# A two-layer attention kernel on eight cores: another order for the last attention periods, and squares written head by head

## The chip, the cores and the metric

The kernel runs on all eight cores of one Trainium2 chip. Each core takes two of the sixteen images and shares nothing with the others; all weights are loaded by every core. The metric is device time in microseconds of the slowest core. Engines are named as in the profile: PE (matmul), PEld (its weight loads), DVE, ACT, POOL, and SP, whose queue issues the DMAs.

## The reference

x is 16 x 14 x 14 x 192, float32. Two pre-activation attention layers are added to it, each on a group norm (32 groups) of x:

```
x = x + attention0(group_norm(x))
x = x + attention1(group_norm(x))
# attention0: q, k, v = x W + b (q and v with a rank-4 addition), 12 heads of 16 channels
#   scores = (q/4) k^T + rel_h + rel_w     (196 x 196 per head; rel_* from q and position tables)
#   out = softmax(scores) v, projected with proj_w, proj_b
# attention1: the same, but q, k and v each pass a 3 x 3 depthwise convolution and a
#   layer norm over the 16 channels of a head, q is added to the attention's output
#   before the projection, and there is no low-rank part
```

## The kernel before

**Sizes.** A core has G = 2 images, T = 196 tokens (two halves of 98), 12 heads, so 24 heads a layer. Queries and keys are stacked to 128 rows (q_aug, k_aug): three copies for a split of high and low parts, the relative-position rows, and four rows that hold the negated row maxima of four heads. These are spread from `high`, `low` and `rel` by DMA (`move`, SP's queue).

**One layer's attention** (`attention` on every engine). Heads go in pairs; two pairs, that is four heads, are a *part*, three parts an image, six parts a layer. For each head PE makes the scores (`scores`, into the two bank_a tiles in turn; the first four heads by `scores_first` into bank_b) and DVE takes the row maxima (`maxima`, `maxima_first`). PE transposes a part's maxima (`transpose_max`), ACT copies them into q_aug (`save_max`). Then PE makes the transposed scores of a pair, maxima already subtracted (`scores_t`, into the two bank_b tiles in turn), ACT takes the exponential (`softmax`) into one of four probs buffers, and PE multiplies with the values (`values`, a *quad* of four heads, into bank_c, half quad % 2). ACT copies the quad to attn (`take_attn`), DVE transposes the sums of the exponentials, inverts and transposes back (`normalise` = `take_sums` + `invert_sums`), POOL multiplies attn with it, and PE projects (`project0`, or `project_attn` in layer 1). The transposed maxima lie in bank_b0, the tile of the even pairs, so each waits for the exponential that frees it.

**What sets the order.** Every engine works in the order in which its program is written; semaphores carry the waits. PE's order within an attention is the list of `attention_steps(layer)`. `USES_A` and `USES_B` are derived from it and number the uses of the tiles. `WARM` says how many idle matmuls (`keep_warm`, 128 x 512, or 196 columns wide) stand in front of a step.

**Between the attentions.** Residual and statistics (DVE), group norm's means and variances by PE (`group_norm_mean`, `group_norm_var`), ACT's logarithm and exponential for the root, apply on DVE; then PE makes the tokens of q, k, v (`tokens_qkv`), ACT moves them to conv_in (`take_qkv`), PE convolves (`convolve`), DVE sums and centres (`channel_sums`, `centre`), ACT squares, DVE sums the squares of q and k (`variance`; POOL those of v), ACT takes the root (`ln_rstds`), DVE scales, PE transposes back (`channels`), and DVE applies gain and bias. `project_residual` puts x, q's projection and the bias into the output ahead of the attention.

## Time and profile before

| | |
|---|---|
| median of three runs | 129.88 us (128.90 to 131.29) |
| profiled execution | 129.74 us |
| its slowest core | core 7, span 127.7 us, mean granted clock 0.941 |
| the other cores | spans 124.3 to 126.1 us, clock 0.954 to 0.973 |
| busy on core 7 | PE 112.0, PEld 85.7, DVE 74.8, ACT 57.3, POOL 23.0 us |
| DMA | 10.80 MB, mean 85 GB/s |

The rows further down are all of core 7. Times are from its first instruction; a line such as L502 is the line in the kernel printed above. PE's busy time contains idle matmuls (L457, 64 of them, 19.6 us), and the weight loads overlap it. A PE row with x8 may stand for four matmuls of the code, as a float32 product is issued in two.

### The profile page before, as it was taken

To read this page: it belongs to the slowest core of one execution; us is meant where nothing else is said; L and a number is where in the kernel's file an instruction comes from. 1 tells how busy PE (TensorE), PEld (TensorE's weight loads), DVE (VectorE), ACT (ScalarE), POOL (GpSimd) and SP (SyncE) were. 2 spreads that over 40 slices of the span, in tenths; PEclk is the share of its full clock that TensorE was granted. 3 is DMA by queue.
4 is the path that set the end of the run, shared out by engine and by line. 5 is a ranking of instruction groups with operands and counts; after the bars stand their busy time and mean duration, and the time that the engine had idled before them with its cause. 6 is when DMAs were issued, how large, how long until landed. Compare 5 with 4: busy or idle time off the path is not lost.

```text
span 127.7 us, 2392 instructions; the slowest of 8 cores (124.3 to 127.7 us)
## 1 busy us (share of the span) xinstructions
PE 112.0 (88%) x920; PEld 85.7 (67%) x920; DVE 74.8 (59%) x192; ACT 57.3 (45%) x97; POOL 23.0 (18%) x34
## 2 busy tenths in 40 slices
PE   6998999927899998982999999999998789999960
PEld 2553559916677776842577979898695667798730
DVE  5957128506465996454722276799468668963251
ACT  0518574610367877610113051574304878754620
POOL 8970060000000111111000000510006601210110
PEclk9996899998569999999689999999999999999997
DMA  3881007457559860010000000074556000000011
GB/s 86 188 223 51 0 25 212 132 148 223 160 140 272 257 213 10 8 15 9 0 0 0 5 0 0 0 215 142 180 172 191 0 5 3 0 5 0 0 47 47
DMA packets 7050, 10.80 MB, mean 85 GB/s; under 512 B 847, under 2 KB 6209, under 8 KB 7040
## 3 DMA queue, kind: packets, MB, share of 16 engines
q1 hardware_dynamic: 7040, 10.66, 29.6%
q8 instruction: 7, 0.11, 0.3%
q14 instruction: 3, 0.02, 0.1%
HBM read 4.56 MB, written 0.30 MB: 38 GB/s over the span
## 4 chain that ended last, share of the span: by engine, by line
PE 58%; DVE 19%; issue 8%; ACT 8%; DMA 3%; POOL 2%; DVEq 0%
PE bank_b L457 7%; PE bank_a L502 5%; PE bank_b L686 4%; PE bank_b L535 4%; PE bank_a L561 4%; PE bank_a L665 4%; PE bank_c L553 4%; PE bank_b L526 4%; PE bank_b L490 4%; ACT probs L1079 3%; PE bank_a L584 3%; PE bank_a L457 3%; DMA q_aug<-rel 3%; DVE rel L821 3%; ACT q_aug L1057 3%
## 5 line engine op out<-in xcount | busy, mean ns | idle before, releaser
L842 DVE TENSOR_REDUCE neg_max<-bank_a 98x2 f32<-98x392 f32 x40 | 21.0, 558 | 7.5 <-PE bank_a L502 7.1
L1079 ACT ACTIVATE probs<-bank_b 98x784 f32<-98x784 f32 x24 | 19.1, 824 | 11.0 <-PE bank_b L535 10.8
L1215 POOL TENSOR_TENSOR attn<-attn,sums 128x196 f32<-128x196 f32 x11 | 6.6, 600 | 55.2 <-DVE sums L867 55.2
L502 PE MATMUL bank_a<-k_aug,q_aug 128*98 128x196 f32 x80 | 15.2, 290 | 0.7 <-ACT y_ahead L1198 0.4
L535 PE MATMUL bank_b<-q_aug,k_aug 128*98 128x196 f32 x96 | 14.1, 273 | 1.6 <-ACT q_aug L1057 1.6
L457 PE MATMUL bank_b<-idle 128*128 128x512 bf16 (+1 forms) x47 | 13.3, 414 | 1.5 <-DVE idle L967 1.2
L502 PEld LDWEIGHTS bank_a<-k_aug,q_aug 128*98 128x98 f32 x80 | 10.7, 180 | 4.9 <-DVE neg_max L842 2.6
L1057 ACT ACTIVATE q_aug<-bank_b 4x784 fp32r<-4x784 f32 x12 | 9.7, 809 | 8.9 <-PE bank_b L526 8.9
L535 PEld LDWEIGHTS bank_b<-q_aug,k_aug 128*98 128x98 f32 x96 | 11.4, 173 | 2.3 <-ACT q_aug L1057 2.2
L553 PE MATMUL bank_c<-probs,v_aug 128*32 128x196 f32 x192 | 11.3, 334 | 0.0
L490 PEld LDWEIGHTS bank_b<-full,rel_w 96*84 96x84 f32 x112 | 9.8, 162 | 0.7 <-DVE full L953 0.4
L490 PE MATMUL bank_b<-full,rel_w 96*84 96x56 f32 x112 | 10.1, 257 | 0.0
L860 DVE STREAM_TRANSPOSE sums_t<-attn 128x224 f32<-128x224 f32 x12 | 4.9, 406 | 8.1 <-issue 7.0
L457 PEld LDWEIGHTS bank_b<-idle 128*128 128x128 bf16 x47 | 4.7, 112 | 5.7 <-issue 2.5
L526 PE MATMUL bank_b<-head_consts,neg_max 98*4 98x98 f32 x48 | 6.6, 266 | 1.2 <-ACT probs L1079 0.9
L584 PE MATMUL bank_a<-attn,w_o 128*96 128x196 f32 x24 | 5.1, 342 | 2.9 <-POOL attn L1215 2.9
L553 PEld LDWEIGHTS bank_c<-probs,v_aug 128*32 128x32 f32 x192 | 6.2, 109 | 1.2 <-issue 0.5
L1044 ACT ACTIVATE rel<-bank_b 84x392 fp32r<-84x392 f32 x8 | 5.3, 668 | 3.0 <-PE bank_b L490 3.0
L1108 ACT ACTIVATE rstd<-bank_c,eps_gn 96x2 f32<-96x2 f32 (+1 forms) x3 | 0.8, 261 | 12.4 <-PE bank_c L478 12.4
L849 DVE TENSOR_REDUCE neg_max<-bank_b 98x4 f32<-98x784 f32 x4 | 3.7, 972 | 4.3 <-PE bank_b L511 4.3
L584 PEld LDWEIGHTS bank_a<-attn,w_o 128*96 128x96 f32 x24 | 3.5, 162 | 4.0 <-POOL attn L1215 3.4
L821 DVE TENSOR_TENSOR rel<-bank_b,rel 84x392 fp32r<-84x392 f32 x8 | 5.3, 694 | 1.4 <-ACT rel L1044 1.4
(114 smaller groups left out, 184.1 us busy)
## 6 DMA issues: line engine op xcount, KB each, us to landing
conv_w<-in_conv_taps SPq DMA_DIRECT2D x3, 771.8 KB
q_aug<-rel SPq DMA_DIRECT2D x16, 128.6 KB
q_aug<-high SPq DMA_DIRECT2D x8, 147.0 KB
k_aug<-high SPq DMA_DIRECT2D x8, 147.0 KB
q_aug<-low SPq DMA_DIRECT2D x4, 147.0 KB
k_aug<-low SPq DMA_DIRECT2D x4, 147.0 KB
w_o<-in_w_o SPq DMA_DIRECT2D x2, 288.0 KB
w_qkv<-in_w_qkv SPq DMA_DIRECT2D x1, 432.0 KB
```

What stands on the lines that cost most here:

```text
L457: mm(tile[:], idle[:, 0:128], idle[:, 0:tile.shape[-1]], start=True, stop=True)
L490: ins = mm(tile_b(use)[0:REL_ROWS, k, n * IC * W:(n + 1) * IC * W], rel_w[:, 2 * layer + axis, H - 1 - at:2 * H - 1 - at, :], src, start=T ...
L502: ins = mm(tile_a(use)[0:HALF, z * T:(z + 1) * T], q_aug[:, n // 2, i, n % 2, z * HALF:(z + 1) * HALF], k_aug[:, n // 2, i, n % 2, :], sta ...
L526: ins = mm(tile_b(use)[0:2 * FP, 0, z * HALF:(z + 1) * HALF], neg_max[:, i, f, z], ident[0:HALF, 0:HALF], start=True, stop=True)
L535: ins = mm(tile_b(use)[0:HALF, m, z * T:(z + 1) * T], k_aug[:, p, i, m, z * HALF:(z + 1) * HALF], q_aug[:, p, i, m, :], start=True, stop=True)
L553: ins = mm(tile_c(quad)[32 * j:32 * j + 32], v_aug[:, z, i, 4 * q + j, :], probs[:, (2 * quad + j // 2) % PROBS, j % 2, z, :], start=(z == ...
L584: ins = mm(tile_a(use)[0:CK, 0:T], w_o[0][:, q, c * CK:(c + 1) * CK], attn[:, i, q, 0:T], start=(q == 0), stop=(q == QUADS - 1))
L821: ins = v.tensor_tensor(lo[:, k].bitcast(F32R), src[:, k], hi[:, k], ALU.subtract)
L842: v.tensor_reduce(neg_max[:, i, n // 4, :, n % 4], tile_a(use)[0:HALF, 0:2 * T].rearrange("p (z t) -> p z t", z=2), AX_X, ALU.max, negate= ...
L1057: s.activation(q_aug[0:2 * FP, f * FP:(f + 1) * FP, i], tile_b(use)[0:2 * FP, 0, 0:T].unsqueeze(1).unsqueeze(1).to_broadcast([2 * FP, FP, ...
L1079: s.activation(probs[0:HALF, pair % PROBS].rearrange("p m z t -> p m (z t)"), tile_b(use)[0:HALF, :, 0:2 * T], ACT.Exp).then_inc(b_done_of ...
L1215: v.tensor_tensor(attn[:, i, q, 0:T], attn[:, i, q, 0:T], sums[:, q, 0:T], ALU.mult).then_inc(attn_ready, 1)
```

## The change

It has six pieces.

1. The transposed maxima move from bank_b0 to the upper columns of bank_c (`tile_max`), with semaphores of their own (`max_full`, `max_done`); `transpose_max` waits for attn_taken in the second image in place of waiting for bank_b0.
2. ACT's order in a period: copy of the maxima, one exponential, attn copy, the other exponential; before, copy, attn copy, two exponentials. DVE's normalisation of a quad stands one part later (`LAG`), ahead of that part's maxima.
3. The last two parts are written out: the projections stand behind the last values, the second image's projections of layer 0 go to bank_b, the last quad of layer 0 is multiplied by DVE as in layer 1, and the residual product of both images is done ahead and copied to y_ahead, so that DVE adds all four outputs.
4. Group norm between the layers goes for both images together, behind all normalisations.
5. The stage between has another order of token products, output bias, warm matmuls and copies; image 0's key copies wait for image 0 alone.
6. The squares of q and k are written as head by channel, so ACT writes with a stride of 16 words and `variance` reads contiguous words. v's squares are as before.

On ACT in the middle of layer 0's attention: L1057 and L1085 are the copies of the maxima, L1079 and L1113 the exponentials, L1071 and L1105 the attn copies. Before:

```order
L1057 ACTIVATE q_aug<-bank_b0 4x2x392
L1071 ACTIVATE attn<-bank_c 128x196
L1079 ACTIVATE probs<-bank_b0 98x784
L1079 ACTIVATE probs<-bank_b1 98x784
L1057 ACTIVATE q_aug<-bank_b0 4x2x392
L1071 ACTIVATE attn<-bank_c 128x196
L1079 ACTIVATE probs<-bank_b0 98x784
L1079 ACTIVATE probs<-bank_b1 98x784
```

and now:

```order
L1085 ACTIVATE q_aug<-bank_c 4x2x392
L1113 ACTIVATE probs<-bank_b1 98x784
L1105 ACTIVATE attn<-bank_c 128x196
L1113 ACTIVATE probs<-bank_b0 98x784
L1085 ACTIVATE q_aug<-bank_c 4x2x392
L1113 ACTIVATE probs<-bank_b1 98x784
L1105 ACTIVATE attn<-bank_c 128x196
L1113 ACTIVATE probs<-bank_b0 98x784
```

The odd pair's exponential has moved ahead of the attn copy, one period later than its partner, and the copy reads bank_c.

On PE at the end of layer 0's attention: L526 and L560 transpose maxima, L535 and L570 are transposed scores, L553 and L588 the values, L584 and L618 the projection. Before:

```order
L526 MATMUL bank_b0<-head_consts,neg_max 4x98 x2
L553 MATMUL bank_c<-probs,v_aug 32x196 x8
L584 MATMUL bank_a0<-attn,w_o0 96x196
L584 MATMUL bank_a1<-attn,w_o0 96x196
L584 MATMUL bank_a0<-attn,w_o0 96x196
L584 MATMUL bank_a1<-attn,w_o0 96x196
L535 MATMUL bank_b0<-q_aug,k_aug 98x196 x4
L584 MATMUL bank_a0<-attn,w_o0 96x196
L584 MATMUL bank_a1<-attn,w_o0 96x196
L535 MATMUL bank_b1<-q_aug,k_aug 98x196 x4
L553 MATMUL bank_c<-probs,v_aug 32x196 x8
```

and now:

```order
L570 MATMUL bank_b0<-q_aug,k_aug 98x196 x4
L588 MATMUL bank_c<-probs,v_aug 32x196 x8
L560 MATMUL bank_c<-head_consts,neg_max 4x98 x2
L570 MATMUL bank_b1<-q_aug,k_aug 98x196 x4
L618 MATMUL bank_a0<-attn,w_o0 96x196
L618 MATMUL bank_a1<-attn,w_o0 96x196
L570 MATMUL bank_b0<-q_aug,k_aug 98x196 x4
L570 MATMUL bank_b1<-q_aug,k_aug 98x196 x4
L588 MATMUL bank_c<-probs,v_aug 32x196 x16
L618 MATMUL bank_a0<-attn,w_o0 96x196
L618 MATMUL bank_a1<-attn,w_o0 96x196
```

The fourth quad's values stand ahead of the last maxima, one projection instead of three stands among the last transposed scores, and five follow the last values.

The diff, cut to its core (`WARM` shows the entries that the text speaks of):

```diff
-WARM = {... ("aug", 0): 0, ... ("xn", 1): 2, ("conv", 0): 4, ("conv", 1): 4, ("conv", 2): 5, ("ln", 0): 1, ... ("max", 1): 6}
+WARM = {... ("aug", 0): 8, ... ("xn", 1): 3, ("conv", 0): 0, ("conv", 1): 0, ("conv", 2): 4, ("ln", 0): 7, ... ("max", 1): 3}
...
+    steps = [("first", 0, 0), ("first", 0, 1)]
+    steps += [("residual", 1, 0), ("residual", 1, 1), ("scores", 0, 4), ("max", 0, 0), ("scores", 0, 5)] if layer else [
+        ("scores", 0, 4), ("scores", 0, 5), ("max", 0, 0)]
...
+    steps += [("scoresT", 1, 4), ("scoresT", 1, 5), ("values", 1, 1), ("values", 1, 2), ("project", 0, 1), ("project", 0, 2)]
+    steps += [("project", 1, q) for q in range(QUADS)]
+    if layer == 0:
+        steps += [("mean", 0, 0), ("mean", 1, 0), ("var", 0, 0), ("var", 1, 0)]
...
+        def tile_max(layer, i, f):
+            return bank_c[0:2 * FP, (part_of(layer, i, f) + 1) % 2, T:2 * T]
...
+        def squares(t):
+            return ln_sq[:, t].rearrange("p r n -> p (r n)").rearrange("p (n r) -> p n r", r=HD)
...
             def transpose_max(layer, i, f):
-                b_wait_free(pe, use)
...
+                if i:
+                    pe.wait_ge(attn_taken, part - 2)
...
             # DVE attention
-                for part in range(G * PARTS - 1):
-                    maxima(layer, heads[0:2])
-                    if part:
-                        normalise(layer, *divmod(part - 1, QUADS))
-                    maxima(layer, heads[2:4])
+                for part in range(G * PARTS - 2):
+                    if part >= LAG:
+                        normalise(layer, *divmod(part - LAG, QUADS))
+                    maxima(layer, [NH * i + n for i, n in later_heads(part)])
+                for quad in range(G * PARTS - 2 - LAG, G * QUADS):
+                    normalise(layer, *divmod(quad, QUADS))
+                dve.wait_ge(sums_ready, (layer + 1) * G * QUADS)
+                take_wait(1)
+                v.tensor_tensor(attn[:, 1, 2, 0:T], attn[:, 1, 2, 0:T], sums[:, 2, 0:T], ALU.mult
+                                ).then_inc(last_attn_ready, 1)
                 if layer == 0:
-                    for c in range(2):
-                        residual0(0, c)
-                    normalise(layer, 1, 1)
-                    statistics(1, 0)
-                    group_norm_spread(1, 0, 1)
-                    normalise(layer, 1, 2)
...
+                    for i in range(G):
+                        for c in range(2):
+                            residual0(i, c)
+                        statistics(1, i)
+                    for i in range(G):
+                        group_norm_spread(1, i, 1)
+                    for i in range(G):
+                        group_norm_apply(1, i, 1)
+                else:
+                    for i in range(G):
+                        add_ahead(i)
...
             def variance(t):
-                v.tensor_reduce(ln_ss[:, t], ln_sq[:, t % 2].rearrange("p r n -> p n r"), AX_X, ALU.add
+                v.tensor_reduce(ln_ss[:, t], squares(t), AX_X, ALU.add
...
             # DVE, between the attentions
-            v.tensor_scalar(w_o[1][:], w_o[1][:], gv1, None, ALU.mult).then_inc(out_w_ready, 1)
...
             centre(1)
+            v.tensor_scalar(w_o[1][:], w_o[1][:], gv1, None, ALU.mult).then_inc(out_w_ready, 1)
             variance(1)
...
             # ACT attention
+                for part in range(1, G * PARTS - 2):
                     save_max(layer, *divmod(part + 1, PARTS))
+                    softmax(layer, *divmod(2 * part + 1, PAIRS))
+                    take_attn(layer, *divmod(part - 1, QUADS))
+                    softmax(layer, *divmod(2 * part + 2, PAIRS))
+                take_attn(layer, 1, 0)
+                save_max(layer, 1, 2)
+                for p in range(PAIRS - 3, PAIRS):
+                    softmax(layer, G - 1, p)
...
             def square(t):
-                s.activation(ln_sq[:, t % 2], ln_x[:, t], ACT.Square, scale=float(HD) ** -0.5).then_inc(sq_ready, 1)
+                dst = ln_sq[:, t % 2] if t == 2 else squares(t).rearrange("p n r -> p r n")
+                s.activation(dst, ln_x[:, t], ACT.Square, scale=float(HD) ** -0.5).then_inc(sq_ready, 1)
...
             # PE, between the attentions
-            group_norm_mean(1, 1, 1)
-            output_bias()
-            group_norm_var(1, 1, 1)
             tokens_qkv(0, 0)
             tokens_qkv(0, 1)
+            tokens_qkv(1, 0)
             convolve(0)
-            tokens_qkv(1, 0)
             tokens_qkv(1, 1)
+            output_bias()
             convolve(1)
...
             tokens_qkv(2, 1)
+            pe.wait_ge(out_w_ready, 1)
+            project_residual(0, 0)
             convolve(2)
-            pe.wait_ge(out_w_ready, 1)
-            for z in range(2):
-                project_residual(1, z)
+            project_residual(0, 1)
             attention(1)
```

## Rows read from the trace of the kernel before

**Rows 1.** The page, clock granted to PE in 40 equal slices, tenths of full

```profile
PEclk9996899998569999999689999999999999999997
```

**Rows 2.** Busy time per engine in stretches, then granted clock and DMA

```profile
26.50:29.00 2.50, 0.00 (x0) 0.00 (x0) 0.00 (x0) 0.34 (x1) 0.00 (x0) 1.00 0.58 171
31.00:37.00 6.00, 5.58 (x30) 4.07 (x28) 3.68 (x7) 2.46 (x3) 0.00 (x0) 0.50 0.51 125
```

**Rows 3.** The chain of waits in order of time: start us, us, what

```profile
54.25 0.42 DVE sums_t L860
...
54.93 0.42 DVE sums L867
...
58.23 0.34 DVE sums_t L860
...
59.98 0.90 PE bank_a L584 x4
...
62.81 2.06 PE bank_c L709 x6
...
65.94 1.31 PE bank_a L665 x8
...
68.99 0.86 PE bank_b L457 x4
...
79.04 0.97 DVE ln_sum L922
```

**Rows 4.** Timeline, the heads of both attentions: start us, us, instruction, idle before

```profile
29.77 1.86 DVE L849 TENSOR_REDUCE neg_max<-bank_b 98x4 f32<-98x784 f32 x2 [3.92 <-PE bank_b L511]
...
37.11 0.81 ACT L1057 ACTIVATE q_aug<-bank_b 4x784 fp32r<-4x784 f32 x1 [0.59 <-PE bank_b L526]
...
96.06 1.86 DVE L849 TENSOR_REDUCE neg_max<-bank_b 98x4 f32<-98x784 f32 x2 [0.41 <-PE bank_b L511]
...
101.86 0.82 ACT L1057 ACTIVATE q_aug<-bank_b 4x784 fp32r<-4x784 f32 x1 [0.15 <-PE bank_b L526]
```

**Rows 5.** Timeline, the steady periods of layer 1's attention

```profile
104.32 0.41 PE L526 MATMUL bank_b<-head_consts,neg_max 98*4 98x98 f32 x3 [0.18 <-ACT probs L1079]
...
105.88 1.04 DVE L842 TENSOR_REDUCE neg_max<-bank_a 98x2 f32<-98x392 f32 x2 [1.13 <-PE bank_a L502]
...
107.40 0.41 PE L526 MATMUL bank_b<-head_consts,neg_max 98*4 98x98 f32 x3
...
111.16 0.81 ACT L1057 ACTIVATE q_aug<-bank_b 4x784 fp32r<-4x784 f32 x1
```

**Rows 6.** Timeline, the last periods of layer 1's attention

```profile
115.87 0.82 ACT L1057 ACTIVATE q_aug<-bank_b 4x784 fp32r<-4x784 f32 x1 [0.60 <-PE bank_b L526]
...
116.42 1.54 PE L614 MATMUL bank_a<-w_o,attn 128*98 128x192 f32 x8
...
117.67 0.66 PE L535 MATMUL bank_b<-q_aug,k_aug 128*98 128x196 f32 x4
...
120.91 0.87 PE L553 MATMUL bank_c<-probs,v_aug 128*32 128x196 f32 x16
...
121.85 0.34 ACT L1071 ACTIVATE attn<-bank_c 128x196 f32<-128x196 f32 x1 [1.29 <-PE bank_c L553]
...
123.77 0.89 PE L614 MATMUL bank_b<-w_o,attn 128*98 128x192 f32 x4 [0.46 <-DVE attn L908]
...
124.44 0.62 DVE L914 TENSOR_TENSOR y_tok<-bank_b,y_ahead 98x192 f32<-98x192 f32 x2 [0.73 <-PE bank_b L614]
```

**Rows 7.** Groups by line, shapes apart, and one line's instructions (ns min/median/max)

```profile
L1079 ACT ACTIVATE probs<-bank_b 98x784 f32<-98x784 f32 x24 | 19.1, 824 | 11.0 <-PE bank_b L535 10.8
...
L939 DVE TENSOR_REDUCE ln_ss<-ln_sq 98x48 f32<-98x768 f32 x2 | 2.9, 1466 | 1.6 <-ACT ln_sq L1139 1.6
...
L1139 ACT ACTIVATE ln_sq<-ln_x 98x768 f32<-98x768 f32 x3 | 2.5, 845 | 5.7 <-DVE ln_x L928 5.7
...
L1044 ACT ACTIVATE rel<-bank_b x8: 481/666/852, 19.9 to 86.5; 84x392 fp32r<-84x392 f32 x8
```

More of the change, by code:

```diff
@@ L116, in attention_uses_a @@
             uses += [("scores", layer, i, n)]
[L117 to L118 removed]
+        elif product == "residual" and n == 0:
+            uses += [("ahead", i)]
+        elif product == "project" and (i, n) == (0, 0):
+            uses += [("proj", layer, i, half) for half in range(2)]
     return uses
```

206 lines of the change are left out of this document (98 added, 108 removed).

## The prediction

> **What bounds the kernel now.** I read the spans of all cores first: core 7 ends last, at 127.7 us. The profiled execution took 129.74 us, 2.04 more than that span; the median of the three runs shown is 129.88, so the two agree and I work on core 7 and add 2.04. Then the chain of waits, in order of time. It never rests on one engine: it runs in rounds PE, ACT, PE, DVE, so an engine's busy share says little, and what counts is where the next round is held up. Four places stand out, and the clock line of the page shows dips at three of its slices' groups: near 10 to 16, 29 to 38 and 61 to 64 us [rows 1].
>
> *The granted clock at the head of layer 0's attention* [rows 2]. PE does nothing from 26.5 to 29.0 (0.00 busy) while the spread copies land, and from 31 to 37 it is granted 0.50, its 1.2 GHz level. The same steps stand in both layers: from the first maxima (DVE L849) to the second copy of the maxima into q_aug (ACT L1057) layer 0 takes 37.11 - 29.77 = 7.34 us and layer 1, granted 2.4 GHz, 101.86 - 96.06 = 5.80 [rows 4]. The dip near 61 to 64 [rows 1] follows PE's wait from 58.2 to 59.98 [rows 3].
>
> *The steady periods* [rows 5]: 104.32 to 107.40, 3.08 us each.
>
> *The last periods* [rows 6]. In layer 1 the last copy of the maxima starts at 115.87, PE then does two projections (1.25 us, to 117.67) before the next scores, the last values start at 120.91, and the last projection at 123.77. In layer 0 the last two normalisations start at 54.25 and 58.23, 4 us apart, because DVE's in-order queue has a group-norm mean between them; the last projection starts at 59.98 and the first token product at 65.94 [rows 3].
>
> *The stage between the attentions* is PE's queue of token products and convolutions with the layer-norm chain of DVE and ACT behind it.
>
> **The change, stretch by stretch.** I step the new order by hand with durations from rows. A time "in layer 1's frame" is layer 1's trace time with all that comes before it unchanged.
>
> *1. Eight warm matmuls ahead of layer 0's attention.* Four take 0.86 at full clock (0.216 each) [rows 3], so eight take 1.73: from 26.3 to 28.0, inside the wait for the copies, which holds PE idle till past 29.0 [rows 2]. They cost nothing, as the DMA hides them; if the copies landed earlier they would cost up to 1.73. PE's idle stretch shrinks from at least 2.5 us to about 1.1. If the clock then stays at 2.4 GHz, layer 0's head takes layer 1's 5.80 in place of 7.34: gain 1.54. In layer 1 that figure holds even a layer-norm root on ACT. Bounds 0 (clock falls all the same) and 1.54; I take 1.54.
>
> *2. The steady periods.* The maxima's transposed copy no longer sits in bank_b0, so `transpose_max` need not wait for an exponential to free it, and ACT's order becomes copy, exponential, attn copy, exponential. The round in one period's terms [rows 5]: from the transposed maxima (104.32) over the values and the next scores to DVE's start on them (105.88) 1.56 us; two maxima 1.04; the scores between and after them another 0.4 to 0.5. That is 3.0 to 3.1 and holds no ACT step at all, so where a period has four heads the round through the two bank_a tiles is next after the exponential. DVE is the second limit: four maxima (2.08) and a normalisation (54.25 to 55.35, 1.10 [rows 3]) are 3.18. Putting normalisation 0 two periods later (LAG) frees one period and fills another. Stepping the second to fifth copies (L1057) from 101.86: 104.62, 107.80 and 110.92, where before the fifth starts at 111.16. Gain 0.24 per layer; bounds -0.3 and +0.6.
>
> *3. The last periods, layer 1* [rows 6]. An exponential takes 0.82 and lets the next start after 0.72, a copy of the maxima 0.82 [rows 6, 7]. From 110.92 on: ACT exponentials and attn copy to 113.35; PE's values(1,0) starts once exponential 7 has ended, 112.49; 0.92 later the last maxima are transposed (113.41), and the last copy starts at 114.00 against 115.87. Then exponentials 9, 10, 11 start at 114.71, 115.56, 116.28 and the last ends at 117.10; values(1,2) on PE 117.14; PE's next instruction 0.92 later, 118.06 (the same distance as between the values and the projections of before). Five projections are now queued behind it, at 0.625 each (two took 1.25): the last starts at 118.06 + 4 x 0.625 = 120.56. DVE is not later: the attn copy starts 0.94 after the values (120.91 to 121.85), 118.08, its own 0.34 and the 1.58 from its end to the projection (122.19 to 123.77) give 120.0. So the bound at the end turns from the normalisation to PE's queue. 123.77 - 120.56 = 3.2 gained, stretch 2's 0.24 within it. What follows (0.67 to the first sum at 124.44, the store) is as before. Bounds: 2.2, if each of the four hand-overs costs 0.25 more than stepped, and 3.8, if the queue were free (120.0).
>
> *4. The last periods, layer 0.* In frame 120.56; layer 0's frame lies 101.86 - 35.57 = 66.29 earlier (35.57 = 37.11 - 1.54), so the last projection starts at 54.3 against 59.98. Of the 5.7, 1.54 is stretch 1's, 0.24 stretch 2's, and 3.9 come from the last periods: normalisations run back to back and no group-norm mean stands between them.
>
> *5. Group norm.* Before: last projection 59.98 to first token product 65.94, 5.96 us, partly at half clock. After: DVE takes residual and statistics of image 0, then of image 1 (about 1.65 each), from 53.6, done at 56.9; means, spreads and variance 0.8, root 0.5 and image 0's apply 0.6 follow, estimates from what lies between 59.98 and 65.94. Token product at 58.8, 4.5 us. Gain 1.46. Bounds 0.9 (the half-clock part alone) and 1.8.
>
> *6. Middle stage.* PE's queue from 58.8: two token products (1.31 each) with 3 warm between (0.65), one more, convolution 2.75, one more, the output bias (2.06 at half clock, so 1.03), convolution 2.86: ends at 71.4. Before, 65.94 to DVE's first sum behind the convolution, 79.04, 13.1 [rows 3]; now 12.6. But seven warm matmuls (1.5) now stand ahead of the transposes, which start at 72.8 where before they followed the convolution at once, near 79.06: gain here 6.26 where 7.14 had been reached.
>
> The *squares*: reading ln_sq with stride costs DVE 1.466 in the mean [rows 7], where a reduction as large from PSUM takes 0.97 [rows 3]; contiguous I take 0.95, gain 0.52 each. ACT writes instead with a stride of 16 words. The nearest row is L1044: the same 392 words take 481 ns with contiguous writes and 852 ns with a stride of 14 words, 0.95 ns a word more [rows 7]. On 768 words that is 0.73 on top of 0.845 (L1139), so about 1.5 to 1.6. Bounds 0.85 (no penalty) and 2.3 (twice the penalty). Sum for q: 0.1 to 0.2 worse, hidden by the seven warm matmuls (the chain would allow 72.4). Sum for k, on the path: 0.1 to 0.2 worse; where 3.5 passed from the end of centring to scaling, 3.65 will. The w_o multiply (0.52) that moved there lies in DVE's wait for ACT.
>
> The Trainium skill, "SBUF — State Buffer", section "Door 1: The DMA port swizzle", says that accesses staying in a 16-byte line run at full bandwidth and each access that crosses pays. Both row pairs agree with it; it speaks against the change as much as for it, since the crossing only moves from the reader to the writer.
>
> Then PE: relative products, four warm, transposes 80.5, token product, one residual (1.04) that stood behind the convolution, four warm, last convolution 84.4 to 87.3. One residual instead of two stands between it and the first scores, and centring on DVE (0.96 + 1.02) is then later than PE: first maxima at 89.4 against 96.06, gain 6.65. The stage loses 0.5 of the 7.14. Bounds -1.6 and +0.3. Image 0's key copies are issued by 84.4, some 4 us before use; layer 1's two residuals behind the first scores cost 0.23 more ahead of the first copy.
>
> **Sum.** 1.54 + 0.24 + 3.9 + 1.46 - 0.5 - 0.23 + 3.2 = 9.6. 129.74 - 9.6 = 120.1 us.
>
> **Rivals.**
> *A. The clock falls all the same* in layer 0's head. For: 1.1 us of idle is left, and no row shows how little idle is enough. Against: both later dips of [rows 1] follow some 2 us or more without work. Gain 9.6 - 1.5: 121.6.
> *B. The hand-overs of the last periods cost more.* PE's queue is in order, and values(1,0) now waits for an exponential ahead of the last maxima. With the lower bounds of stretches 3 and 4 (-1 each), of group norm (-0.5) and of the middle (-0.7): 123.2.
> *C. ACT's strided write is free or PSUM-like.* Then both squares save 0.53; q's is hidden behind the warm matmuls, k's shows 0.7: 119.4. The Trainium skill's rule on crossings speaks against this one.
> *D. Slower than before.* The compressed tail leaves PE at half clock through the projections and the middle stage: the bias matmuls took 2.06 there [rows 3]. PE's queue of 13 us in the middle and 3 us of projections in each layer would cost up to 19 us more; it would turn the sign from 9.6 us on, which is a half-clock stretch of about 19 us. The profile has none over 9 us, and the new order has fewer idle stretches.
> *E. The new order does nothing:* the waits of the round are others than the freed ones: 129.5. Against: layer 0's 4 us between normalisations is plainly DVE's queue.
>
> **Numbers.** Forecast 0.62 (its own range 118.4 to 121.3), A 0.15, B 0.14, C 0.05, D 0.02, E 0.02. The range runs from 118.2 (C with the upper bounds of 3 and 5) to 123.2 (B). Faster by over 2%, which is about what a measurement of this kernel tells from no change: 0.96; within 2%: 0.02; slower: 0.02.
>
> **What would show it.** Granted clock 1.0 from 30 to 38; second copy of the maxima near 35.6; layer 0's last projection near 54.3; first token product near 58.8; squares of 1.5 and sums of 0.95 for q and k, 0.845 for v; first maxima of layer 1 near 89.4; PE's five projections back to back at the end, the last at 114. I am wrong if the clock falls, if periods are over 3.2, or if the last projection waits for DVE.

## The result and the profile after

The changed kernel takes 119.01 us in the median of its runs (118.22 to 119.91), the kernel before 129.39 beside it (128.26 to 131.29). The ratio is 0.923 (95% interval 0.911 to 0.935): faster by 7.7%. The prediction was 120.1. Some executions are in a slower state; medians of experiments are of all executions, ratios of the fast ones alone. The profiled execution took 118.46 us; its cores span 115.3 to 116.5, and core 7, the slowest, is read below beside core 7 of before (127.7).

The page of the changed kernel: the clock granted to PE in 40 slices, which answers to [rows 1]. All three dips are gone.

```profile
PEclk9999999999999999999999999999999999999998
```

Stretches of core 7 of the changed kernel (PE, PEld, DVE, ACT and POOL busy, granted clock, DMA share, GB/s), which answer to [rows 2].

```profile
26.50:29.00 2.50, 1.09 (x11) 0.94 (x11) 0.29 (x1) 0.00 (x0) 0.00 (x0) 1.00 0.80 234
31.00:37.00 6.00, 5.08 (x50) 3.99 (x51) 4.61 (x10) 3.99 (x5) 0.00 (x0) 1.00 0.76 183
```

PE now does something in the wait for the spread copies, and the six microseconds behind it are granted 2.4 GHz, where 1.2 GHz had been granted.

The chain of waits of the changed kernel, core 7 (start us, us, what), which answers to [rows 3].

```profile
24.96 1.73 PE bank_a L489 x8
26.69 1.41 issue
28.09 0.59 PE bank_b L540 x4
...
51.69 1.99 PE bank_b L618 x12
...
57.38 1.57 PE bank_a L696 x8
...
70.31 1.51 PE bank_a L489 x7
71.82 0.68 PE bank_a L730 x8
```

The eight warm matmuls end at 26.69, and 1.41 us are left to the first scores. The three projections of image 1 in layer 0 run back to back from 51.69; the last starts two thirds in, near 53.0 (59.98 before). The first token product starts at 57.38 (65.94 before).

The timeline of the changed kernel, core 7, which answers to [rows 4] and [rows 5]: the head of layer 0, then of layer 1, then steady periods by their copies of the maxima.

```profile
28.71 1.86 DVE L881 TENSOR_REDUCE neg_max<-bank_b 98x4 f32<-98x784 f32 x2 [4.21 <-PE bank_b L540]
...
34.47 0.81 ACT L1085 ACTIVATE q_aug<-bank_c 4x784 fp32r<-4x784 f32 x1 [0.16 <-PE bank_c L560]
...
88.34 1.85 DVE L881 TENSOR_REDUCE neg_max<-bank_b 98x4 f32<-98x784 f32 x2
...
94.26 0.81 ACT L1085 ACTIVATE q_aug<-bank_c 4x784 fp32r<-4x784 f32 x1 [0.15 <-PE bank_c L560]
...
100.02 0.82 ACT L1085 ACTIVATE q_aug<-bank_c 4x784 fp32r<-4x784 f32 x1 [0.65 <-PE bank_c L560]
...
103.12 0.82 ACT L1085 ACTIVATE q_aug<-bank_c 4x784 fp32r<-4x784 f32 x1 [0.66 <-PE bank_c L560]
```

Layer 0's head takes 34.47 - 28.71 = 5.76 us (7.34 before). From the second copy to the fifth, layer 1 takes 2.68 + 3.08 + 3.10 = 8.86 (9.30 before).

The end of the changed kernel, same view, which answers to [rows 6]: the sixth copy, the last two values, the five projections, the last normalised multiply and the sum.

```profile
105.94 0.81 ACT L1085 ACTIVATE q_aug<-bank_c 4x784 fp32r<-4x784 f32 x1
...
108.11 0.88 PE L588 MATMUL bank_c<-probs,v_aug 128*32 128x196 f32 x16
...
109.14 0.87 PE L588 MATMUL bank_c<-probs,v_aug 128*32 128x196 f32 x16 [0.15 <-issue]
...
109.94 1.54 PE L644 MATMUL bank_a<-w_o,attn 128*98 128x192 f32 x8
...
111.32 2.11 PE L644 MATMUL bank_b<-w_o,attn 128*98 128x192 f32 x12
111.59 0.36 DVE L925 TENSOR_TENSOR attn<-attn,sums 128x196 f32<-128x196 f32 x1
...
113.22 0.62 DVE L945 TENSOR_TENSOR y_tok<-bank_b,y_ahead 98x192 f32<-98x192 f32 x2 [0.74 <-PE bank_b L644]
```

The sixth copy comes 2.82 us after the fifth (4.71 before), and PE's projections run without a gap. The multiply on which the last of them waits ends at 111.95, before PE has reached it (near 112.6): PE's queue is the bound here.

The squares of the changed kernel, groups by line with shapes apart (busy us, mean ns), then the k part of the timeline. They answer to [rows 7].

```profile
L970 DVE TENSOR_REDUCE ln_ss<-ln_sq 98x48 f32<-98x768 f32 x2 | 1.9, 953 | 1.6 <-ACT ln_sq L1175 1.5
```

```profile
73.47 1.00 DVE L959 SCALAR_TENSOR_TENSOR ln_x<-ln_sum,bank_b 98x384 f32<-98x384 f32 x2
73.59 2.00 POOL L1274 TENSOR_TENSOR low<-full,high 96x392 fp32r<-96x392 f32 x2 [22.22 <-ACT high L1221]
74.51 1.52 ACT L1175 ACTIVATE ln_sq<-ln_x 98x768 f32<-98x768 f32 x1 [0.40 <-DVE ln_x L959]
...
74.63 1.28 DVE L1050 TENSOR_SCALAR w_o<-w_o,head_consts 128x576 f32<-128x576 f32 x1
...
76.06 0.95 DVE L970 TENSOR_REDUCE ln_ss<-ln_sq 98x48 f32<-98x768 f32 x1
...
78.12 0.96 DVE L975 TENSOR_TENSOR ln_out<-ln_x,ln_rstd 98x768 f32<-98x768 f32 x1
```

The strided write makes the square 1.52 us (0.845 before), the contiguous read makes the sum 0.95 (1.466). From the end of centring, 74.47, to scaling, 78.12, are 3.65 us, as stepped. The multiply of w_o took 1.28 us, where a trace of before has 0.52 for it; it ended 0.12 ahead of the square, so that it cost nothing in this order.

On core 7 the account of 127.7 - 116.5 = 11.2 us is: start 1.06, head of layer 0 1.58, periods of layer 0 0.46, its last periods 3.88 (13.58 from the fifth copy to the last projection before, 9.7 now), group norm 1.56, middle stage -0.84, head of layer 1 -0.12, its periods 0.44, its last periods 3.18.

### The profile page after: what moved, and what is told of

It is laid out like the page before. It is cut to its first block, busy times and chain, and to the rows that moved or that the text cites. A ratio compares the mean times of both kernels' runs of the same rounds, so it can differ in the third digit from the quotient of the medians.

```text
span 116.5 us, 2402 instructions; the slowest of 8 cores (115.3 to 116.5 us)
## 1 busy us (share of the span) xinstructions
PE 106.2 (91%) x923; PEld 83.3 (72%) x923; DVE 75.4 (65%) x196; ACT 57.9 (50%) x96; POOL 22.4 (19%) x33
## 4 chain that ended last, share of the span: by engine, by line
PE 75%; DVE 9%; issue 5%; ACT 4%; DMA 3%; SPq 0%; DVEq 0%; ACTq 0%
PE bank_b L519 8%; PE bank_c L588 7%; PE bank_b L570 6%; PE bank_a L531 5%; PE bank_b L717 5%; PE bank_a L489 5%; PE bank_a L696 5%; PE bank_a L596 5%; DVE neg_max L874 4%; DMA head_consts<-in_head_consts 3%; PE bank_b L489 3%; PE bank_c L560 3%; ACT q_aug L1085 3%; PE bank_c L717 2%; PE bank_c L696 2%
## 5 line engine op out<-in xcount | busy, mean ns | idle before, releaser
L1113 ACT ACTIVATE probs<-bank_b 98x784 f32<-98x784 f32 x24 | 19.0, 808 | 2.2 <-PE bank_b L570 2.1
L570 PE MATMUL bank_b<-q_aug,k_aug 128*98 128x196 f32 x96 | 13.5, 263 | 1.7 <-ACT q_aug L1085 1.4
L1085 ACT ACTIVATE q_aug<-bank_c 4x784 fp32r<-4x784 f32 x12 | 9.8, 815 | 9.7 <-PE bank_c L560 9.7
L531 PE MATMUL bank_a<-k_aug,q_aug 128*98 128x196 f32 x80 | 13.8, 273 | 0.7
L570 PEld LDWEIGHTS bank_b<-q_aug,k_aug 128*98 128x98 f32 x96 | 10.5, 163 | 3.1 <-ACT q_aug L1085 2.1
L531 PEld LDWEIGHTS bank_a<-k_aug,q_aug 128*98 128x98 f32 x80 | 9.6, 163 | 4.4 <-issue 2.4
L588 PE MATMUL bank_c<-probs,v_aug 128*32 128x196 f32 x192 | 11.2, 334 | 0.5 <-issue 0.3
L489 PE MATMUL bank_b<-idle 128*128 128x512 bf16 x31 | 9.8, 443 | 1.2 <-DVE idle L998 1.2
L519 PE MATMUL bank_b<-full,rel_w 96*84 96x56 f32 x112 | 10.1, 257 | 0.0
L588 PEld LDWEIGHTS bank_c<-probs,v_aug 128*32 128x32 f32 x192 | 6.3, 109 | 2.2 <-issue 1.5
L1175 ACT ACTIVATE ln_sq<-ln_x 98x768 f32<-98x768 f32 x3 | 3.9, 1293 | 6.3 <-DVE ln_x L959 6.3
L560 PE MATMUL bank_c<-head_consts,neg_max 98*4 98x98 f32 x48 | 6.0, 247 | 0.8 <-DVE neg_max L881 0.8
L489 PE MATMUL bank_a<-idle 128*128 128x512 bf16 x25 | 6.1, 380 | 0.5 <-DVE w_qk L1018 0.5
L953 DVE TENSOR_REDUCE ln_sum<-bank_b 98x48 f32<-98x768 f32 x2 | 1.9, 958 | 7.1 <-PE bank_b L717 7.1
L1274 POOL TENSOR_TENSOR low<-full,high 96x392 fp32r<-96x392 f32 x2 | 2.0, 1023 | 22.2 <-ACT high L1221 22.2
L489 PEld LDWEIGHTS bank_b<-idle 128*128 128x128 bf16 x31 | 3.2, 115 | 4.3 <-issue 1.9
```

What stands on the lines that cost most here:

```text
L489: mm(tile[:], idle[:, 0:128], idle[:, 0:tile.shape[-1]], start=True, stop=True)
L519: ins = mm(tile_b(use)[0:REL_ROWS, k, n * IC * W:(n + 1) * IC * W], rel_w[:, 2 * layer + axis, H - 1 - at:2 * H - 1 - at, :], src, start=T ...
L531: ins = mm(tile_a(use)[0:HALF, z * T:(z + 1) * T], q_aug[:, n // 2, i, n % 2, z * HALF:(z + 1) * HALF], k_aug[:, n // 2, i, n % 2, :], sta ...
L560: ins = mm(tile_max(layer, i, f)[:, z * HALF:(z + 1) * HALF], neg_max[:, i, f, z], ident[0:HALF, 0:HALF], start=True, stop=True)
L570: ins = mm(tile_b(use)[0:HALF, m, z * T:(z + 1) * T], k_aug[:, p, i, m, z * HALF:(z + 1) * HALF], q_aug[:, p, i, m, :], start=True, stop=True)
L588: ins = mm(tile_c(quad)[32 * j:32 * j + 32], v_aug[:, z, i, 4 * q + j, :], probs[:, (2 * quad + j // 2) % PROBS, j % 2, z, :], start=(z == ...
```

## Experiments

Each was timed beside the kernel before, in three rounds or more, and is compared with the changed kernel. The spans are of a core in the middle of the eight, where the changed kernel has 115.6. A span also holds what comes ahead of layer 0's first maxima, and these start anywhere from 27.2 to 29.8 us, once at 32.3, by core and by run, though only the two runs on the warm matmuls edit anything ahead of them. From these maxima to its end every core of the changed kernel takes 87.65 to 87.80 us, here and in after_again. This time, called *from the first maxima* and given as the median of the eight cores (87.72), tells 0.1 us apart where the span does not.

**after_again.** No edit.

> The changed kernel once more, as the base of the runs beside it. 118.2 to 119.9 us; typical cores end at 115.6 us, the slowest one to two us later where its clock dips at 10 to 14 us.

Measured: 120.58 us, ratio 0.926 (0.916 to 0.937); middle core 115.65, from the first maxima 87.73. Single cores reach 117.5 to 117.9 in some executions of the changed kernel, at a mean granted clock of 0.967 to 0.986 where the others have 0.996 to 1.0. In after_again one reaches 119.8 at 0.956 and one 120.0 at 0.997, so the clock is not the only cause; what the other is, no trace shows. So the time of the slowest core scatters by 2 us and more, and the middle core is the finer gauge, and the time from the first maxima finer still.

**no_head_warm.**

```diff
-        ("aug", 0): 8,
+        ("aug", 0): 0,
```

> The changed kernel without the eight warm matmuls ahead of layer 0's attention. Theory: they hold the clock, so without them the granted clock falls to 0.5 somewhere in 28 to 38 us on most cores, the stretch from layer 0's first maxima to the second copy of the maxima grows from 5.76 to about 7.3 us, and the time by 1.5 (1.3%). Rival: the new order of the group norm and the copies holds the clock by itself; then stretch and time stay within 0.3 us.

Measured: 121.17 us, 0.940 (0.926 to 0.954); middle core 117.1. Stretches of its core 1:

```profile
24.50:28.00 3.50, 0.53 (x6) 0.56 (x7) 0.00 (x0) 0.18 (x1) 0.00 (x0) 1.00 0.72 212
28.00:30.00 2.00, 1.60 (x15) 1.19 (x13) 1.91 (x3) 0.00 (x0) 0.00 (x0) 0.72 0.84 203
30.00:35.00 5.00, 4.58 (x24) 3.53 (x24) 2.87 (x6) 2.46 (x3) 0.00 (x0) 0.50 0.76 202
```

The head falls to 1.2 GHz once more and takes 7.14 us on this core, 7.37 on core 5. But the dip stands on six cores of eight; in the kernel before it stands on all. From the first maxima, four of the six lose 1.3 to 1.6 us and two, with a short dip, 0.3 and 0.6; the two that keep the clock take 87.7 and 87.8, as in the changed kernel.

**before_head_warm.** The kernel before with the same eight warm matmuls and nothing else.

```diff
-        ("rel", 0, 1): 0, ("aug", 0): 0,
+        ("rel", 0, 1): 0, ("aug", 0): 8,
```

> The kernel before with those eight warm matmuls alone. Theory: first maxima to second copy falls from 7.34 to 5.8 us and the time by 1.5 us, to a ratio of 0.988. Rival: the dip comes from elsewhere, ratio 1.00, stretch 7.3.

Measured: 128.71 us, ratio 1.000 (0.993 to 1.007). The step worked where it was put: no core has a dip in the head, which takes 5.81 us. The middle core spans 124.0 for 125.25, so most of the 1.5 us arrives there. The slowest core is not faster, against the expectation. The chain of its core 5 and the clock of the stretches show what comes later:

```profile
56.21 1.62 PE bank_a L584 x4
```

```profile
54.00:58.00 4.00, 1.79 (x5) 1.39 (x6) 1.88 (x9) 0.00 (x0) 0.60 (x1) 0.78 0.04 5
58.00:60.00 2.00, 2.00 (x11) 1.33 (x10) 1.77 (x8) 0.46 (x2) 0.00 (x0) 0.59 0.00 0
```

Layer 0's last projection waits for DVE's last normalisation and POOL's multiply behind it, PE is busy 1.79 of 4 us, and the clock falls: the projection takes 1.62 where [rows 3] has 0.90. This dip is on six cores here, on four of the kernel before, and on none of the changed one. From layer 0's sixth copy of the maxima to layer 1's first maxima, a core that keeps the clock takes 45.4 us in both kernels; the four of the kernel before take 46.6, and of the six here four take 46.5 and two 48.0. From the first maxima these two take 97.7 and 97.8 us, within 0.3 of the slowest cores of the kernel before (97.8 to 98.0). So the gain of the warm matmuls reaches the slowest core only where this later dip is gone too, as in the changed kernel. Whether the first dip's absence brings on the second is not settled.

**old_squares.**

```diff
-                v.tensor_reduce(ln_ss[:, t], squares(t), AX_X, ALU.add
+                v.tensor_reduce(ln_ss[:, t], ln_sq[:, t % 2].rearrange("p r n -> p n r"), AX_X, ALU.add
...
-                dst = ln_sq[:, t % 2] if t == 2 else squares(t).rearrange("p n r -> p r n")
+                dst = ln_sq[:, t % 2]
```

> The changed kernel with the squares of q and k written contiguously and summed with stride, as before. Theory from the rows: the square falls from 1.51 to 0.845 us and the sum rises from 0.95 to 1.47; centre to scale of k gets 0.14 us shorter, q's is hidden behind the seven warm matmuls; the time is the same within 0.3 us, if anything shorter. Rival: the head-by-head layout is worth what the sum alone saves, then the time grows by 0.5 to 1.0 us.

Measured: 119.54 us (118.1 to 122.85); middle core 115.6, the same. But from the first maxima it takes 87.97, 0.25 more, and this lies in one place: from layer 0's sixth copy to layer 1's first maxima its eight cores take 42.47 to 42.52 us, those of the changed kernel 42.20 to 42.23. The k part on its core 3:

```profile
73.33 0.84 ACT L1175 ACTIVATE ln_sq<-ln_x 98x768 f32<-98x768 f32 x1 [0.39 <-DVE ln_x L959]
...
73.46 1.28 DVE L1050 TENSOR_SCALAR w_o<-w_o,head_consts 128x576 f32<-128x576 f32 x1
...
74.66 1.47 DVE L970 TENSOR_REDUCE ln_ss<-ln_sq 98x48 f32<-98x768 f32 x1
...
77.23 0.96 DVE L975 TENSOR_TENSOR ln_out<-ln_x,ln_rstd 98x768 f32<-98x768 f32 x1
```

The square is 0.67 us shorter and the sum 0.52 longer, as expected. Yet from the end of centring, 73.29, to scaling are 3.94 us, where the changed kernel has 3.65 and the expectation a little less than that. The square ends at 74.17, but the w_o multiply holds DVE, and the longer sum starts at 74.66, behind it: the shorter square is hidden behind the multiply, and the longer sum is not. So the expectation had the sign wrong. The half of the change named in its title is worth 0.25 us, because it takes work from DVE's queue. The Trainium skill, "SBUF — State Buffer", section "Door 1: The DMA port swizzle", has the price on each access that leaves a 16-byte line; both ends of the swap agree (square 0.84 and 1.52 us, sum 0.95 and 1.47). And the w_o multiply takes 1.28 here too, so the strided write isn't what slows it.

**old_act_order.** ACT's attn copy ahead of the first exponential of a part.

```diff
-                    softmax(layer, *divmod(2 * part + 1, PAIRS))
                     take_attn(layer, *divmod(part - 1, QUADS))
+                    softmax(layer, *divmod(2 * part + 1, PAIRS))
```

> The changed kernel with ACT's order in the three middle periods as before: copy of the maxima, attn copy, two exponentials. Theory that the round through the two score tiles (PE and DVE) bounds a period: the periods of copies two to five stay at 3.07 to 3.1 us, time the same within 0.4. Rival: the ACT order carries it. The first exponential of the period then starts 0.7 us later, behind the attn copy, and holds PE's transposed scores; each of three periods grows by 0.3 to 0.7 in both layers, 2 to 4 us in all.

Measured: 119.79 us, 0.927 (0.919 to 0.935); middle core 116.1. On core 2 the copies of layer 0 are 2.68, 3.15 and 3.14 apart (2.68, 3.07, 3.10 on the changed kernel's core 2), and the sixth follows after 3.06 for 2.82. Over all cores ACT's order is worth about 0.05 in each of two periods and 0.24 in the last; from the first maxima it takes 88.36, 0.64 more for both layers.

**no_lag.** Each part is normalised one part after its values, ahead of all four maxima.

```diff
-LAG = 2
+LAG = 1
```

> The changed kernel with each normalisation one period earlier on DVE, as before, but ahead of all four maxima of the period. Theory: DVE stands waiting for the attn copy in front of maxima whose scores are ready 0.4 to 0.7 us sooner, and then normalises 1.1 us before them, in the second period; that period grows from 3.07 to about 4.5, later ones stay near 3.1 to 3.3. With two layers 2 to 4 us slower. Rival: DVE has room (it idles 4.8 us ahead of the maxima), and the time stays within 0.5.

Measured: 129.61 us, 1.002 (0.997 to 1.007), 10 us slower than the changed kernel and far more than expected. Timeline of its core 6:

```profile
35.74 0.81 ACT L1085 ACTIVATE q_aug<-bank_c 4x784 fp32r<-4x784 f32 x1 [0.34 <-PE bank_c L560]
...
37.16 0.30 ACT L1105 ACTIVATE attn<-bank_c 128x196 f32<-128x196 f32 x1
...
37.59 0.06 DVE L814 MEMSET scratch<- 1x1 f32 x1 [1.72 <-ACT attn L1105]
...
38.62 2.15 DVE L874 TENSOR_REDUCE neg_max<-bank_a 98x2 f32<-98x392 f32 x4
...
40.63 0.82 ACT L1085 ACTIVATE q_aug<-bank_c 4x784 fp32r<-4x784 f32 x1 [2.46 <-PE bank_c L560]
```

DVE waits 1.72 us for this period's attn copy, does the normalisation, and only then the maxima, without which PE can't go on to the next copy: 40.63 - 35.74 = 4.89 us for a period of 3.1. The copy, the normalisation and all four maxima stand one behind the other in a closed loop, so the whole of it is paid in every period. The expectation had the wait right, but only in one period. On this core the three steps from the third copy to the sixth take 14.13 us in layer 0 and 14.03 in layer 1, where the changed kernel has 9.0: 10.2 us for both layers, which is the loss.

**lag_in_middle.** The order of before on DVE: two maxima, the normalisation of the part just done, two maxima.

```diff
-                    if part >= LAG:
-                        normalise(layer, *divmod(part - LAG, QUADS))
-                    maxima(layer, [NH * i + n for i, n in later_heads(part)])
+                    heads = [NH * i + n for i, n in later_heads(part)]
+                    maxima(layer, heads[0:2])
+                    if part >= 1:
+                        normalise(layer, *divmod(part - 1, QUADS))
+                    maxima(layer, heads[2:4])
```

> The changed kernel with DVE's order in a part exactly as in the kernel before: two maxima, the normalisation of the quad before, two maxima. The run with the normalisation ahead of all four maxima took 129.6 us, far more than the 2 to 4 expected of it. Theory A: what hurt there was that DVE waited for an attn copy in front of maxima that PE needs before it can reach the next values; in the middle, where the copy is done, the periods of copies two to five stay at 3.07 to 3.3 us, and typical cores end at 115.6 to 116.6. Theory B: the later normalisation itself (one period more for the attn copy to arrive) carries the gain of the new order; then this order too costs 3 us or more over the two layers.

Measured: 119.58 us, 0.928 (0.922 to 0.934); middle core 115.6; the copies are 2.67, 3.15 and 3.08 apart. From the first maxima it takes 87.95, 0.23 more: 0.07 in the 3.15, and 0.09 in each layer's step to the sixth copy. So the lag of two is worth 0.2 us over the order of before, and avoids what no_lag shows.

**old_projections.** Two of image 0's projections among the last transposed scores.

```diff
-    steps += [("scoresT", 1, 4), ("scoresT", 1, 5), ("values", 1, 1), ("values", 1, 2), ("project", 0, 1), ("project", 0, 2)]
+    steps += [("project", 0, 1), ("scoresT", 1, 4), ("project", 0, 2), ("scoresT", 1, 5), ("values", 1, 1), ("values", 1, 2)]
```

> The changed kernel with all three projections of the first image among the last transposed scores, as before, and three instead of five behind the last values. Theory: the last transposed scores, exponentials and values come 1.0 to 1.25 us later; the end is then bound by DVE's last normalisation and multiply instead of PE's queue, so the last projection comes 0.5 to 0.9 later in each layer, 1 to 1.8 in all. Rival: PE's queue of five was the bound and two less in it pays: 0 to 0.6 faster.

Measured: 121.09 us, 0.937 (0.928 to 0.945); middle core 116.7. From the first maxima it takes 89.21, 1.5 more, 1.0 of it in layer 0 and 0.5 in layer 1, within what was expected. In layer 1 PE waits 0.41 us (core 1) for POOL's multiply ahead of the last two projections, so the bound at the end has turned back to the normalisation.

**norm_mean_between.** The group norm of layer 0 as before: residual, statistics and spread of image 0 ahead of the last normalisation, its mean ahead of the last projection.

```diff
-        steps += [("mean", 0, 0), ("mean", 1, 0), ("var", 0, 0), ("var", 1, 0)]
+        steps += [("mean", 0, 0), ("project", 1, 2), ("mean", 1, 0), ("var", 0, 0), ("var", 1, 0)]
...
+                    if layer == 0 and quad == G * QUADS - 1:
+                        for c in range(2):
+                            residual0(0, c)
+                        statistics(1, 0)
+                        group_norm_spread(1, 0, 1)
```

> The changed kernel with, at the end of layer 0's attention, residual, statistics and spread of the first image ahead of DVE's last normalisation, and PE's first group-norm mean ahead of the last projection, as before. Theory: DVE's queue then holds the last normalisation behind residual, statistics, and a mean that PE makes only after projection four; layer 0's last projection starts about 2.8 us later (12.5 instead of 9.7 after the fifth copy of the maxima), and half a microsecond or so comes back in group norm, so typical cores end 2.0 to 2.4 later. Rival: what is done early is saved later, cost 0 to 0.5.

Measured: 122.21 us, 0.947 (0.941 to 0.953); middle core 117.9, 2.3 more; from the first maxima 90.27, 2.55 more. From the first maxima to the first token product it takes 31.22 us on core 4, 28.67 on the changed kernel's core 1, which is the same 2.55. Its timeline shows the detour:

```profile
49.45 0.60 POOL L1254 TENSOR_TENSOR attn<-attn,sums 128x196 f32<-128x196 f32 x1 [2.68 <-DVE sums L901]
50.07 0.75 DVE L906 SCALAR_TENSOR_TENSOR xT<-bank_a,chan_consts,xT 96x196 f32<-96x196 f32 x2 [0.70 <-PE bank_a L620]
...
52.67 0.40 DVE L894 STREAM_TRANSPOSE sums_t<-attn 128x224 f32<-128x224 f32 x1
...
54.20 0.90 PE L620 MATMUL bank_b<-attn,w_o 128*96 128x196 f32 x4 [1.99 <-DVE attn L932]
```

The last normalisation starts at 52.67, though its input was there by 49.25, and PE stands idle for 1.99 us. Behind this wait cores 0 and 1 lose the clock (granted 0.64 and 0.65 from 54 to 58 us) and take 0.9 us more than the other six.

**residual_in_tail.** Layer 1's two residuals of image 1 among the last transposed scores, ahead of the fourth quad's values and the sixth copy, in place of behind the first scores. ACT's copy of their result, not shown, moves with them.

```diff
-    steps += [("residual", 1, 0), ("residual", 1, 1), ("scores", 0, 4), ("max", 0, 0), ("scores", 0, 5)] if layer else [
+    steps += [("scores", 0, 4), ("max", 0, 0), ("scores", 0, 5)] if layer else [
...
+        if last and layer:
+            steps += [("residual", 1, 0), ("residual", 1, 1)]
```

> The changed kernel with image 1's residual products (2.0 us of PE) among the last transposed scores of layer 1, where image 0's stood before, instead of in front of its second maxima. Theory: PE's queue there is on the chain, so the last copy of the maxima comes 1.5 to 2.0 later, the head gets 0.2 to 0.3 shorter, and typical cores end 1.3 to 1.8 later. Rival: they fit into PE's waits of that stretch, cost under 0.4.

Measured: 122.18 us (122.03 to 123.34); middle core 118.3, 2.7 more; from the first maxima 90.64, 2.9 more, and 2.0 on core 0, which keeps the clock. Fifth to sixth copy on core 2 takes 5.06 us for 2.82. That is the expected kind of cost, larger. Not expected was the head: 6.53 us on core 2, though work was taken out of it. PE's timeline on its core 0, then on its core 4, the same instructions:

```profile
89.59 0.50 PE L562 MATMUL bank_c<-head_consts,neg_max 98*4 98x98 f32 x4 [1.43 <-DVE neg_max L883]
...
90.99 0.61 PE L572 MATMUL bank_b<-q_aug,k_aug 128*98 128x196 f32 x4 [0.37 <-ACT q_aug L1087]
```

```profile
88.94 0.50 PE L562 MATMUL bank_c<-head_consts,neg_max 98*4 98x98 f32 x4 [1.43 <-DVE neg_max L883]
...
90.34 0.98 PE L572 MATMUL bank_b<-q_aug,k_aug 128*98 128x196 f32 x4 [0.37 <-ACT q_aug L1087]
```

Both cores stood idle for the same 1.43 us, where the two residuals had been. Then core 4 was granted 0.50 from 90 to 93 us and its four transposed scores took 0.98; core 0 kept 1.00, and they took 0.61. Seven cores went the way of core 4, with heads of 6.4 to 6.8 us; core 0's took 5.74. The residuals had covered idle time of PE, which is part of what they are worth where they stand.

**fewer_warm.** Fewer warm matmuls in the middle stage: nine fewer ahead of the last convolution and the two transposes, and three ahead of the token products of one image only.

```diff
-        ("conv", 2): 4, ("ln", 0): 7, ("ln", 1): 4,
+        ("conv", 2): 1, ("ln", 0): 3, ("ln", 1): 2,
...
-                    keep_warm(bank_b[0][:, 1], WARM["xn", 1])
+                    keep_warm(bank_b[0][:, 1], 0 if i else WARM["xn", 1])
```

> The changed kernel with fewer warm matmuls between the attentions: the three ahead of the second token product gone, three instead of seven ahead of q's transposes, two instead of four ahead of k's, one instead of four ahead of the last convolution. Theory: of these the first (0.65 us), part of the second (0.3) and the last (0.4 to 0.6) lie on PE's path while its inputs are ready, so the stage from the first token product to layer 1's first maxima falls from 30.96 to about 29.4, and the time by 1.3 to 1.6. Rival: without them the granted clock falls in this stage and costs 1 us or more, so nothing is gained.

Measured: 117.63 us (116.9 to 120.83), 0.908 (0.898 to 0.918); middle core 114.1, 1.5 less; from the first maxima 86.32, 1.4 less. PE in the middle stage of its core 4:

```profile
68.52 0.81 PE L489 MATMUL bank_a<-idle 128*128 128x512 bf16 x3
69.58 0.88 PE L730 MATMUL bank_a<-head_consts,ln_out 98*96 98x98 f32 x8 [0.25 <-DVE ln_out L975]
```

With three warm matmuls PE is ready 0.25 us before the layer norm's output is; with seven the transposes started at 71.66, 0.5 after the layer norm's scaling had ended (70.20 + 0.96). The stage takes 29.57 us for 30.96 on core 7 of the changed kernel, and the clock is granted in full on every core (0.996 to 1.0). This is the fastest version of the study, though in one of its four executions a single core spans 118.8 us at full clock; no trace shows why.

**reordered_middle.** On top of fewer_warm, the first convolution ahead of a token product, the output bias behind the second, and DVE's two small steps moved.

```diff
+            tokens_qkv(1, 0)
...
-            tokens_qkv(1, 0)
...
-            output_bias()
...
+            output_bias()
```

> The kernel with fewer warm matmuls, and with q's convolution ahead of the third token product, the output bias behind k's convolution, its sum in DVE's wait for k's squares, and the weight scaling in DVE's wait for v's convolution. Theory: q's convolution starts once its tokens are copied, 0.5 to 0.6 us sooner, and the layer-norm chain of both carries that on; the stage from the first token product to layer 1's first maxima falls from 29.57 to about 29.0, typical cores from 114.0 to 113.4. Rival: k's convolution or the relative products of PE bound the stage instead, and nothing changes.

Measured: 124.19 us (118.3 to 125.05); middle core of the profiled execution 114.9; from the first maxima 87.31, worse than fewer_warm by 1.0, where 0.6 better was expected. PE on its core 3:

```profile
59.78 2.94 PE L717 MATMUL bank_b<-conv_in,conv_w 126*98 126x48 f32 x32 [0.67 <-ACT conv_in L1165]
62.55 2.84 PE L696 MATMUL bank_a<-w_qkv,xn_pad 97*126 97x192 f32 x16
66.07 2.94 PE L717 MATMUL bank_b<-conv_in,conv_w 126*98 126x48 f32 x32 [0.67 <-ACT conv_in L1165]
```

Both convolutions now wait 0.67 us for ACT's copy of their input, which a token product or the output bias had covered; the transposes come 14.46 us after the first token product for 13.18. The w_o multiply, now alone, takes 0.51. In four of its five executions one to three cores span 121 to 123 us at a granted 0.93 to 0.94; where, no trace of them shows.

## Why the prediction held, point by point

The time came out inside the range, and most terms of the sum held. Two did not: the steady periods gained twice what was stepped, and the middle stage lost more. The value put on the squares was wrong in sign.

*1. Warm matmuls.* Held: 5.76 us for 5.80, granted 1.00. The idle stretch left was 1.41 us, not 1.1. Both experiments on it agree, with a correction: without them the changed kernel loses the clock on six cores of eight, and in the kernel before they don't make the slowest core faster. Rival A is out.

*2. Steady periods.* Mis-sized: 0.24 a layer was stepped, 0.45 measured, within the bounds. Steps of 2.76, 3.18 and 3.12 became 2.67, 3.07 and 3.09. DVE's queue sets them, as its normalisations start 3.11 apart in layer 1 (100.08 and 103.19): the stepped 1.10 of a normalisation is 1.02 with a maximum right behind it. The reasons stand in part: ACT's order is worth 0.05 in each of two periods (old_act_order), the lag 0.07 once (lag_in_middle). Most of the 0.45 is the first step, 2.67 us for 3.0 before, and neither run gives that back. Before, PE waited there for an exponential ahead of the transposes (the 0.18 of [rows 5] at 104.32); that wait is gone, which points at the tile of the maxima. What the tile alone is worth was not tried.

*3 and 4. Last periods.* Held: without the periods' 0.24, 2.96 and 3.9 were forecast, 3.18 and 3.88 measured. The 0.2 too little in layer 1 is the step to the sixth copy, 2.82 us where 3.08 was stepped. PE's five projections are the bound at the end, as forecast. Moving two of them back costs 1.5 over both layers. Rival B is out.

*5. Group norm.* Held: 4.4 us for 4.5. With the old order of layer 0's end, 2.5 us are lost, which joins points 4 and 5.

*6. Middle stage.* The loss of 0.5 was 0.84. PE's queue up to the transposes took 14.28 us, not 14.0, and what follows 16.68, not 16.6. The forecast rightly had the seven warm matmuls on the path; fewer_warm shows that taking four of them and eight others out gives back 1.4. The squares and sums took what was stepped, 1.52 and 0.95. What they are worth was mis-stepped: the prediction has k's part 0.1 to 0.2 worse by them, and old_squares shows it 0.25 better, because the w_o multiply took 1.28 where 0.52 was taken for it, and so hides a shorter square. Rival C is out, as the strided write has its price.

*Head of layer 1.* Held: 2.73 us to the first copy where before took 2.54, 0.19 more for 0.23 forecast; over the whole head it is 0.12 more.

*What the sum did not hold.* The first maxima came at 28.71 us for 29.77. In the trace of before, core 7 had been granted less from 10 to 16 us [rows 1]; in this execution of the changed kernel it was not. The changed kernel has such a dip too, on core 0 in after_again's profiled execution, so this 1.06 us isn't the change's. The other terms add up to 10.1 us on core 7, where 9.6 was forecast: 0.4 more from the periods of both layers, 0.2 from layer 1's last periods, 0.1 each from group norm and layer 1's head, and 0.3 less from the middle stage. With 0.08 less around the span (1.96 for 2.04), the profiled execution lies 1.6 below the forecast. The median lies only 1.1 below, as in other executions single cores are slowed. That two misses of opposite sign partly cancel, and that the slowest core's scatter brings the median nearer to the forecast, is luck. So is the close agreement on a core in the middle of the eight, where the gain is 125.25 - 115.6 = 9.65 us: the forecast was worked out on core 7, whose dip near 61 us only four cores of the kernel before have.

Two bounds of the prediction are summed wrongly. Rival B takes 0.7 for the middle stage, where the stage's own bound of -1.6 gives 1.1 and so 123.7. The lower end, rival C with the upper bounds of 3 and 5, comes to 119.4 - 0.6 - 0.3 = 118.5, not 118.2. The measured time lies inside the range either way.

Rivals D and E are refuted: the page of the changed kernel has no half-clock stretch left, and each place named in the forecast moved earlier.

## What to carry to other kernels

Between two dependent engines, read what the in-order queue holds at the moment the last input arrives: group-norm steps ahead of a normalisation cost 2.5 us, and a normalisation ahead of all maxima 1.6 to 1.8 in each of three periods a layer, while a normalisation between the maxima, two on each side, costs about 0.1 a layer. Filler matmuls are right where PE waits for a transfer and wrong where it waits only a little for another engine; count both, in the trace, against the wait that they stand in. Turning a strided read into a strided write moves the price to another engine, and pays where the reader's queue is full and the writer's is not. Here it was worth 0.25 us though the pair of instructions got 0.15 longer, because a third one filled the reader's queue up to the end of the write. A step by the two durations alone misses that.

Compare stages, counted from an event that the edit doesn't move, and not spans: the 0.25 us stood on all eight cores and in no span.

## What the runs showed of the hardware

- *The same idle time, two outcomes for the clock.* In residual_in_tail seven cores fell to 1.2 GHz behind an idle stretch of 1.43 us and a second of 0.37, and core 0 didn't fall behind the same two. In layer 0's head of the changed kernel 1.41 us were left idle on core 7, and no core fell. Without the eight warm matmuls 2.7 to 3.3 us were idle there, and six cores of eight fell. The same program at the same place falls on one core and not on another.
- *A DVE multiply beside a POOL one.* The w_o multiply, 128 x 576 from and to SBUF, took 0.52 and 0.51 us with POOL idle (before, reordered_middle) and 1.28 in each kernel in which POOL's low product ran at the time, with a strided square beside it or not. Started at 74.63, it ended at 75.91; 0.52 of work puts its begin at 75.39, 0.2 ahead of the end of POOL's second product, near 75.6. The Trainium skill, "SBUF — State Buffer", section "Who interferes with whom", has tensor_scalar among the DVE instructions that can take the pair of ports shared with GpSimd, and the first to start holds the pair for the whole of its instruction: by that rule the multiply waits and POOL doesn't, and the trace agrees to within this 0.2, as POOL's two products took 2.00 us here and 1.99 in the kernel before with no multiply beside them.
- *ACT's strided write.* 768 words took 0.84 us contiguous and 1.52 with a stride of 16 words, 0.88 ns a word more; DVE's sum took 0.95 contiguous and 1.46 strided.
